# A graph layer on one core: first MLP weights loaded in the edge stage, a reordered last batch, and 53 unguarded expert tiles

**Trace summary.** One profiled execution on the slowest core, in us unless ns is written; L12 is line 12 of the kernel. 1 busy time (PEld: TensorE's weight loads), 2 busy tenths in 40 slices (PEclk: granted clock), 3 DMA queues, 4 the chain that ended last, 5 costly groups with the idle time before them and its releaser, 6 DMA issues. The chain is left out here.

```text
span 2197.5 us, 33446 instructions
## 1 busy us (share of the span) xinstructions
PE 1781.7 (81%) x10022; PEld 1420.9 (65%) x10023; DVE 1188.2 (54%) x2750; ACT 803.8 (37%) x1624; POOL 1155.5 (53%) x1121
## 2 busy tenths in 40 slices
PE   4267777777778889988886989675899999999996
PEld 3255555555555556655555878564688888888885
DVE  7354554554545555555553767769444544454443
ACT  4133232332323333333322567330344444444443
POOL 1577777777777777777760000220344444444443
PEclk8688888888878898888887999668899999999998
DMA  7566666666666676676652646776123222322332
GB/s 250 184 208 216 214 227 211 219 222 210 225 207 222 220 238 227 225 237 223 226 191 84 220 151 224 203 245 230 36 48 48 43 44 48 48 43 44 48 48 30
DMA packets 142023, 356.34 MB, mean 162 GB/s; under 512 B 33130, under 2 KB 79625, under 8 KB 127611
## 3 DMA queue, kind: packets, MB, share of 16 engines
q0 software_dynamic: 66624, 157.12, 26.9%
q1 hardware_dynamic: 69068, 198.31, 26.2%
q10 hardware_dynamic: 6255, 0.10, 0.3%
HBM read 297.49 MB, written 57.94 MB: 162 GB/s over the span
## 5 line engine op out<-in xcount | busy, mean ns | idle before, releaser
L190 POOL DMA_INDIRECT gathered<-xn_rows,src_table x832 | 821.6, 988 | 260.4 <-issue 252.8
L816 PE MATMUL bank<-edge_attr,dst_select 128*128 128x256 f32 x1664 | 534.0, 492 | 229.0 <-DVE node_sum L642 171.7
L816 PEld LDWEIGHTS bank<-edge_attr,dst_select 128*128 128x128 f32 x1664 | 411.6, 253 | 347.7 <-ACT edge_attr L730 212.2
L630 DVE TENSOR_TENSOR edge_attr<-gathered,edge_attr 128x512 f32<-128x512 f32 x416 | 260.8, 688 | 468.0 <-DMA gathered<-xn_rows,src_table 464.4
L730 ACT ACTIVATE edge_attr<-edge_attr 128x2048 f32<-128x2048 f32 x104 | 198.7, 1910 | 732.7 <-DVE edge_attr L630 732.7
L1797 PE MATMUL bank<-rowsT_parts,expert_weights 128*128 128x256 f16 x3564 | 409.4, 274 | 10.0 <-issue 6.3
L1797 PEld LDWEIGHTS bank<-rowsT_parts,expert_weights 128*128 x3564 | 346.8, 98 | 59.0 <-issue 18.0
L1758 POOL DMA_INDIRECT out<-expert_out,output_row_of_slot x108 | 183.4, 1698 | 301.2 <-ACTq L1856 278.8
L1903 DVE SCALAR_TENSOR_TENSOR gated<-bank,silu 128x512 f32<-128x512 f32 x216 | 120.6, 558 | 184.9 <-ACT silu L1842 173.7
L1810 PE MATMUL bank<-expert_weights,gated_parts 128*128 x1836 | 209.3, 273 | 0.4 <-DVE gated_parts L1911 0.4
L1810 PEld LDWEIGHTS bank<-expert_weights,gated_parts 128*128 128x128 f16 x1836 | 179.5, 98 | 21.5 <-issue 0.7
(11 more groups left out here) (274 smaller groups left out, 1883.4 us busy)
## 6 DMA issues: line engine op xcount, KB each, us to landing
edge_attr<-in_edge_attr SPq DMA_DIRECT2D x104, 1024.0 KB
raw_weights<-in_L_ffn_w SPq DMA_DIRECT2D x32, 544.0 KB, 4.6
expert_weight_parts<-weight_parts SPq DMA_DIRECT2D x32, 544.0 KB, 3.1
expert_weights<-expert_weight_parts SPq DMA_DIRECT2D x8, 2176.0 KB, 24.4
gathered<-xn_rows,src_table POOLq DMA_INDIRECT x832, 3.2
rows_in<-xn_rows SPq DMA_DIRECT2D x48, 128.0 KB
rows_in<-in_x SPq DMA_DIRECT2D x48, 128.0 KB
residual_rows<-key SPq DMA_DIRECT2D x48, 128.0 KB, 2.3
```

The lines of the kernel that those rows point to most:

```text
L190: pool.indirect_dma_start(out=rows[:, e, :], out_offset=None, in_=k.xn_d[:, :], in_offset=bass.IndirectOffsetOnAxis(ap=k.src[:, b, e:e + 1 ...
L630: last = dve.tensor_tensor(ea[:, e:e + ADDED, :], ga[:, e:e + ADDED, :], ea[:, e:e + ADDED, :], ALU.add)
L816: last = pe.matmul(WINP[j % 2][:, 0:C], SEL[j % 3][:, e, :], EA[j % 3][:, e, :], start=e == 0, stop=e == EK - 1)
```

**Starting point.**

- median of 3 runs: 2200.09 us (2200.0 to 2203.48)
- profiled execution, own time: 2199.33 us
- its span: 2197.5 us, 33446 instructions
- busy: PE, DVE, ACT, POOL: 81%, 54%, 37%, 53% of the span
- mean granted TensorE clock: 0.877 of full speed
- edge stage, about: from 110 to 1170.6 us
- graph network stage: 1173.4 to 1385.7 us
- expert stage, first call: 1540.5 to 2192.9 us

**Computes.**

```python
xn  = layernorm(x)
# graph network
msg = relu(xn[src] + edge_attr);  h = xn + scatter_add(msg, dst)
h   = relu(batchnorm(h @ W1 + b1)) @ W2 + b2      # 256 -> 512 -> 256
h   = layernorm over the graph, then graph norm, then relu;  gnn = xn + h
# mixing: linear attention over all nodes
q, k, v = centred parts of xn @ W_qkv + b_qkv
k2 = l2_normalize(k*k / sum(k*k), over nodes);  q2 = l2_normalize(q*q / sum(q*q))
mix = (v + q2 @ (k2.T @ v) / sqrt(N)) @ W_out + b_out
x   = x + gnn + mix
# mixture of experts: 8 experts, the best 2 of each node, hidden size 682
t   = layernorm(x);  gates, ids = top2(softmax(t @ router_w.T))
x   = x + sum over the two of gate * (silu(t @ w1[e].T) * (t @ w3[e].T)) @ w2[e].T
```

**Modification.**

- `xnT` is split in two tensors: `xnT_first` with the first 7 tiles, which lives on until the end of the residual stage, and `xnT_rest`. A helper, `turned_tiles`, picks the tensor.
- W1, the nine columns and the empty rows of the graph network stage are no tensors of their own any more: they are views of `xnT_first`. W1 and the columns are loaded by SP in the edge stage, once the first 7 tiles have been copied out in the second pass (batch 61, behind the store of tile 5). The graph network stage loads W2 only, and TensorE waits for W1 ahead of its first product and for W2 ahead of the second layer, in place of waiting for both at the start.
- In the last batch ScalarE does the query work of tile 48 before the relu, and TensorE `mixed` before the scatter, with a wait for the residual two tiles back. VectorE makes residual 48 before it sums the last two windows.
- SP's wait for the stores of the results moves from the end of the edge stage into the graph network stage, behind the write of the empty rows and ahead of the raw weights.
- `USUAL` goes from 54 to 53: the first call of the expert stage has 53 tiles (two written out, 25 times two, one written out), the guarded second call three.

```diff
-USUAL = FT - 2
+USUAL = FT - 3
+FIRST = 7
@@ build
+            k.XNA = sb("xnT_first", [128, FIRST, CB, NP], F32, big)
+            k.w1_in, k.col_in = k.sem("gnn_w1_in"), k.sem("gnn_columns_in")
+            k.r_out = [k.sem(f"residual_out{h}") for h in range(2)]
+            words = k.XNA[:, :, :, :].rearrange("p t b n -> p (t b n)")
+            at = CB * HID
+            k.W1 = words[:, 0:at].rearrange("p (b n) -> p b n", b=CB)
+            k.fill = words[:, at:at + TT // 128 * C].rearrange("p (t c) -> p t c", c=C)
...
-                k.XNT = sb("xnT", [128, PT, CB, NP], F32, mid)
+                k.XNB = sb("xnT_rest", [128, PT - FIRST, CB, NP], F32, mid)
+def turned_tiles(k, t, n):
+    return k.XNA[:, t:t + n, :, :] if t < FIRST else k.XNB[:, t - FIRST:t - FIRST + n, :, :]
@@ edge_mix_stage, SP
+            def mlp_weights():
+                sp.wait_ge(xs_done, PT + FIRST)
+                sp.dma_start(k.W1, A["L0_gnn_W1"].rearrange("(b p) n -> p b n", p=128)).then_inc(k.w1_in, 16)
+                with nc.allow_non_contiguous_dma("one word a partition"):
+                    for i, name in enumerate(("L0_gnn_b1", "L0_gnn_bn_gamma", "L0_gnn_bn_beta")):
+                        sp.dma_start(k.cols[:, i, :], A[name].rearrange("(b p) -> p b", p=128)).then_inc(k.col_in, 16)
+                    for i, name in enumerate(("L0_gnn_b2", "L0_gnn_ln_w", "L0_gnn_ln_b", "L0_gnn_gn_w", "L0_gnn_gn_b", "L0_gnn_gn_ms")):
+                        sp.dma_start(k.outs[:, i, :], A[name].rearrange("(b p) -> p b", p=128)).then_inc(k.col_in, 16)
@@ the loop over batches
                 if is_tile(b - P2 - 2):
                     store(b - P2 - 2)
+                if b - P2 == FIRST:
+                    mlp_weights()
             for t in range(NB - P2 - 2, PT):
                 store(t)
-            sp.wait_ge(r_out[0], 16 * ((PT + 1) // 2))
-            sp.wait_ge(r_out[1], 16 * (PT // 2))
@@ edge_mix_stage, VectorE
+            for t in range(NB - P2 - 2, PT):
+                residual(t)
             for b in range(NB - LATER, NB):
                 into_tiles(b)
-            for t in range(NB - P2 - 2, PT):
-                residual(t)
@@ edge_mix_stage, ScalarE
             for b in range(NB):
-                relu(b)
+                if b < NB - 1:
+                    relu(b)
...
-            for t in range(NB - P2 - 1, PT):
-                query_fourth(t)
-                query_turned(t)
-                query_norm(t)
+            assert NB - P2 - 1 >= PT
+            relu(NB - 1)
@@ edge_mix_stage, TensorE, turn(b)
-                scatter(b, b)
                 t = b - P2 - 1
+                if b < NB - 1:
+                    scatter(b, b)
+                else:
+                    pe.wait_ge(r_done, t - 1)
                 if is_tile(t):
                     mixed(t, t, rows_of(t))
+                if b == NB - 1:
+                    scatter(b, b)
@@ gnn_mlp_stage, SP
-            sp.dma_start(W1[:, :, :], ...).then_inc(w_in, 16)
-            sp.dma_start(W2[:, :, :], ...).then_inc(w_in, 16)
-            (the nine loads of columns)
+            sp.dma_start(W2[:, :, :], ...).then_inc(w2_in, 16)
             sp.wait_ge(empty, 1)
             sp.dma_start(k.acc_d[N:N + TT, :]..., fill[:, :, :]).then_inc(empty_out, 16)
...
+            sp.wait_ge(k.r_out[0], 16 * ((PT + 1) // 2))
+            sp.wait_ge(k.r_out[1], 16 * (PT // 2))
             for n in range(NRAW):
                 load(n)
@@ gnn_mlp_stage, TensorE
-            pe.wait_ge(w_in, 32)
...
+                if c == 0:
+                    pe.wait_ge(k.w1_in, 16)
                 up(c, c % 2)
+            pe.wait_ge(w2_in, 16)
```

More of the change, by code:

```diff
@@ L133, in build @@
             k.UT = k.UTn[:, :, :].rearrange("p t c -> p (t c)")[:, 0:CB * N].rearrange("p (b n) -> p b n", b=CB)
+            k.XNA = sb("xnT_first", [128, FIRST, CB, NP], F32, big)
[5 more added lines that the diff above has]
+            k.fill = words[:, at:at + TT // 128 * C].rearrange("p (t c) -> p t c", c=C)
+            at += TT // 128 * C
+            k.cols = words[:, at:at + 3 * FB].rearrange("p (i b) -> p i b", b=FB)
+            k.outs = words[:, at + 3 * FB:at + 3 * FB + 6 * CB].rearrange("p (i b) -> p i b", b=CB)
             with ExitStack() as mid:
-                k.XNT = sb("xnT", [128, PT, CB, NP], F32, mid)
+                k.XNB = sb("xnT_rest", [128, PT - FIRST, CB, NP], F32, mid)
                 lasting, early = k.sem, []
@@ L294, in _ @@
                     if v == NP:
-                        act.activation(k.XNT[:, tile(n, g):tile(n, g) + w, :, :].rearrange("p t b n -> p (t b n)"),
+                        act.activation(turned_tiles(k, tile(n, g), w).rearrange("p t b n -> p (t b n)"),
                                        bank[m % BANKS][:, 0:w * C], ACT.Copy).then_inc(tr_free, 1)
                     else:
-                        act.activation(k.XNT[:, tile(n, g), :, 0:v],
+                        act.activation(turned_tiles(k, tile(n, g), 1)[:, 0, :, 0:v],
                                        bank[m % BANKS][:, 0:C].rearrange("p (b n) -> p b n", b=CB)[:, :, 0:v], ACT.Copy).then_inc(tr_free, 1)
@@ L536, in edge_mix_stage @@
     xt_in = [sem(f"rows_in_{h}") for h in two]
-    r_out = [sem(f"residual_out{h}") for h in two]
+    r_out = k.r_out
     added, relu_done, win_full, evac = (sem(n) for n in (
@@ L780, in rowsT @@
                 v = rows_of(n % PT)
-                act.activation(XS[n % 2][:, :, 0:v], k.XNT[:, n % PT, :, 0:v], ACT.Copy).then_inc(xs_done, 1)
+                act.activation(XS[n % 2][:, :, 0:v], turned_tiles(k, n % PT, 1)[:, 0, :, 0:v], ACT.Copy).then_inc(xs_done, 1)
             for b in range(NB):
-                relu(b)
+                if b < NB - 1:
+                    relu(b)
                 if is_tile(b + 1 - P1):
@@ L1025, in gnn_mlp_stage @@
     width = lambda c: min(UP, N - c * UP)
-    W1 = sb("w1_gnn", [128, CB, HID], F32, st)
+    W1, cols, outs, fill = k.W1, k.cols, k.outs, k.fill
     W2 = sb("w2_gnn", [128, FB, C], F32, st)
-    cols = sb("hidden_columns", [128, 3, FB], F32, st)
-    outs = sb("out_columns", [128, 6, CB], F32, st)
     HT = sb("hiddenT", [128, FB, N], F32, st)
@@ L1038, in gnn_mlp_stage @@
     gs = sb("graph_sums", [128, 6], F32, st)
-    fill = sb("empty_row", [128, TT // 128, C], F32, st)
-    w_in, col_in = sem("gnn_weights_in"), sem("gnn_columns_in")
+    w2_in, col_in = sem("gnn_w2_in"), k.col_in
     h_full, h_used = sem("hidden_full"), sem("hidden_copied")
@@ L1068, in _ @@
         def _(sp):
[L1069 to L1075, removed]
+            sp.dma_start(W2[:, :, :], A["L0_gnn_W2"].rearrange("(b p) n -> p b n", p=128)).then_inc(w2_in, 16)
             sp.wait_ge(empty, 1)
```

**Effect.** Change in run time: -1.1%.

The changed kernel took 2179.32 us in the median of 4 runs (2177.23 to 2182.41), the kernel before 2201.72: ratio 0.989, 95% interval 0.9877 to 0.9904. Measured again later beside the experiments (c1_after) it took 2174.98, ratio 0.9881, interval 0.9864 to 0.9897. The forecast was 2175.0.

What follows compares the result with a forecast made beforehand. Bounds: TensorE's matmuls in the expert stage, GpSimd's gather issuing in the edge stage, and two waits between stages. Terms -6.3 - 6.0 - 1.3 - 11.5 + 0 = -25.1 us gave 2175.0 us; range 2168 to 2183.

Steps and rivals of the forecast that it cites:

- No wait for weights: Start of the graph network stage: transposes begin about 0.1 us after the barrier, no longer waiting for weights; 6.3 us gone.
- Last batch and last store: End of edge stage: last arrival at the barrier moves from SP's store wait to VectorE's last sums; 6.0 us gone.
- Clock: Start of graph network stage: shorter idle time may keep TensorE at 2.4 GHz; -1.3 us, half of 2.8 at stake.
- rival B: TensorE's clock stays up over both gaps, ahead of the last scatter and the next stage: 2171 us, chance 0.13.
- One tile: Expert stage: 53 unguarded tiles, one less, saves 11.5 us; the guarded stage stays off by the router's counts.
- Batch 61: Edge stage: SP's ten added weight and column issues, 6 us of its work, cost 0, at most 6 us.
- The base: Time the savings were taken from: profiled run's own time 2199.33 us, median of the runs shown 0.8 above it.
- GpSimd's issuing sets this pace: Second half of edge stage: gather issues, only 0.3 us apart, set the pace; a batch is some 10.5 us.
- what other engines do has room: Second half of edge stage: work of other engines and SP fits within a batch of some 10.5 us.

Runs made afterwards that it cites:

- a3_last: Kernel before with the new order of the last batch and the wait for the stores moved to the next stage: 2194.39 us, ratio 0.9971.
- b3_split: Changed kernel with each VectorE selection in four instructions in place of one: 2170.2 us, ratio 0.986.
- d3_adds: Changed kernel with the adds in eight instructions in place of four, the selection in one: 2190.75 us, ratio 0.996.
- d1_fine: Changed kernel with the selection in four instructions and the adds in eight: 2168.25 us, ratio 0.9861.
- e1_eight: Changed kernel with eight adds and the selection in eight instructions of 128x128: 2231.3 us, ratio 1.0137.
- a1_tiles: Kernel before with 53 unguarded expert tiles and nothing else changed: 2188.97 us, ratio 0.9947.
- a4_late: Changed kernel with the loads of W1 and the columns in batch 103 in place of 61: 2174.33 us.
- c2_late: Changed kernel with the loads of W1 and the columns in batch 103 in place of 61, measured once more: 2176.51 us.

**Why the prediction was right, step by step.**

- *No wait for weights, -6.3.* Right. TensorE is released by the barrier; alone with the loads in batch 61 it measured -7.9 in time and 5.4 to 6.0 in the boundary of the profile, so what the median has beyond 6.3 is probably spread.
- *Last batch and last store, -6.0.* Right: -6.2 alone. The order of ends came as written: residual 48 done at 1166.02, last sums 1171.23. One thing was missed: the last sums begin 1.14 us behind the scatter's end (in a3_last too) in place of 0.77. The profile puts it down to "issue". The new order alone does not make it, since b3_split, d3_adds, d1_fine and e1_eight have the same order and 0.77; the cause stays open. Beside this term the prediction set a figure of the Trainium skill ("DMA: Bandwidth & Descriptors", "Anatomy of one DMA — SWDGE (gpsimd) path"), by which the estimate was -4.7. The page states it for DMAs that GpSimd issues, and this store is SP's. The earlier stores of this kind landed in 2.3 us in the median, near that figure, but the last one was waited for 3.5 us. The measured -6.2 has an interval of -8.8 to -4.2 and can't tell the two apart; the 8.87 and 2.77 us in the profiles, 6.1 apart, bear out the trace's figure.
- *Clock, -1.3.* The amount was met, the way was not. The term was half of a gain that would come whole or not at all: 16 matmuls in 5.7 us or in 3.6. They took 4.37, 4.74 and 4.77, because the clock had fallen by the time the stage began but rose 3.4 us (c1_after: 4.1) into the work in place of 5.8. That this comes to 0.9 to 1.3 us is luck. The scatter stayed at half clock for most of its time (5.26 in after, 6.03 in c1_after), as expected, and rival B is out: the clock was low behind both idle times. Its argument, gaps of 5.6 and 4.5 us against falls after 5.4 and 5, does not hold, since falls came 2.0 and 2.1 us behind the last matmul too.
- *One tile, -11.5.* Right: -11.6 alone, -11.9 in the last row of the table. The steps between the last x42 groups are still 11.35 and 11.78, and there are 106 row additions. The guarded call stayed off. The margin of 68 pairs is that to one more tile; the expert with 1837 pairs is 45 from one tile fewer, which could not have switched it on.
- *Batch 61, 0.* Right as far as the medians tell. The ten issues took 6.7 us, from 725.18 to 731.86, against the 6 forecast, the edge load followed at 731.90, and the add it was for was still released by gathers:

```profile
750.17 1.29 DVE L655 TENSOR_TENSOR edge_attr<-gathered,edge_attr 128x512 f32<-128x512 f32 x2 [3.29 <-DMA gathered<-xn_rows,src_table]
```

- *The base.* What the prediction did not have is that an edge stage's own length differs by several us from execution to execution of the same code (1152.25 and 1156.89 in before and a1_tiles, 1159.37 and 1154.42 in after and c1_after), because it hangs on how VectorE's and GpSimd's instructions meet. "GpSimd's issuing sets this pace" was right, "what other engines do has room" was wrong in this one respect: VectorE's instructions hold GpSimd up, and 35 to 40 us of the stage are that. The gap between the first median and the forecast, 4.3 us, is of this size; that it has this cause is shown for the profiles, and only likely for the medians.
- *The stretches between.* The third row gave 2 us back in both profiles of the changed kernel (354.9 and 355.3 against 352.8). The change is not what does it: a4_late and c2_late are one kernel and have 351.9 and 355.3. Part of the difference is the clock. TensorE idles 9.3 us ahead of the second layer and begins it at half clock in all of them, and the clock rose 5.8, 6.2 and 6.1 us into the work in after, c1_after and c2_late, 3.7 in before and 2.8 in a4_late. The second layer took 88.3 to 88.9 us in the first three, 87.4 and 87.1 in the others. The rest lies in the stages behind it and was not followed up.

**What to carry to other kernels.**

At a barrier between stages, list each engine's last arrival and what it waits for next: two idle times of 6 us here were one last result with its store, and a weight load that the first instructions did not need. Taken out one at a time they paid 5.0 and 5.4 to 6.0 us in the profiles. When the pace of a stage is set by GpSimd issuing indirect DMAs, compare the sum of its issue durations between two traces first; here it explained every difference in the stage's length to within 1.5 us. A VectorE instruction with two wide SBUF inputs is then not free even if VectorE idles, and an edit that seems neutral can shift the two engines into a better or a worse pattern, so a few us from one profile prove nothing.

**What the runs showed of the hardware.**

- A GpSimd indirect DMA issue that is caught by a TENSOR_TENSOR with two SBUF inputs ends 0.82 us behind it: 1.43 us in place of 0.95 where it began 0.60 us into a selection of 1.21. A SCALAR_TENSOR_TENSOR with a PSUM input did not hold the 81 issues that it met at the same moment. The Trainium skill, "SBUF — State Buffer", section "SBUF: two separate sides", calls the port pair that the two engines share an exclusive lock, held for the whole instruction by whichever starts first; by it a VectorE instruction with two SBUF inputs takes part only against a GpSimd operation that reads SBUF. For VectorE's instructions of 128x256 and more the traces agree. For eight instructions of 128x128 in a row the issue waited out the whole run of 1.71 us: the lock was not handed over between them. The other way round no hold is to be seen: the selections of before and c1_after last 1.21 to 1.27 us whether or not an issue is under way when they start.
- How VectorE's work is cut decides how often the two meet, and the meeting repeats from batch to batch: the selections held 19 issues in c1_after and 96 to 103, about one a batch, in the three kernels with eight adds, with the same elements worked on by both engines.
- TensorE's granted clock fell from 2.4 to 1.2 GHz at different distances from its last matmul: 2.0, 2.1, 4.8 and 5.4 us in four idle times of after, c1_after and before.
